# The last sequence's two adapter layers behind the MLPs: FP32 matmuls on whole operands in place of three FP32R passes on split ones

**Profile.** How to read it: one execution, slowest core, us unless ns; L and a number is a source line. 1 busy time by engine, 2 the same in 40 slices (tenths; PEclk the granted TensorE clock), 3 DMA queues, 4 the chain that set the end, 5 groups by cost and what they waited for, 6 DMA issues and landing times.

```text
span 189.7 us, 3199 instructions
## 1 busy us (share of the span) xinstructions
PE 177.0 (93%) x1105; PEld 157.3 (83%) x1105; DVE 122.2 (64%) x298; ACT 101.9 (54%) x206; POOL 50.6 (27%) x64
## 2 busy tenths in 40 slices
PE   5989999999999999999999999999999999999650
PEld 4668999988888888888888888898999999998430
DVE  2789989989744846845123874636931275589994
ACT  3386779397378471596165456093772434833210
POOL 2055472676410505304500000611200014006101
PEclk9999999999999999999999999999999999999995
DMA  3995306135420373600000000000000000000113
GB/s 111 258 346 180 114 2 221 44 97 196 133 88 3 122 223 106 199 19 0 0 0 0 0 5 0 0 5 0 0 3 0 0 0 5 0 0 3 57 55 111
DMA packets 7824, 12.84 MB, mean 68 GB/s; under 512 B 1136, under 2 KB 2176, under 8 KB 7808
## 3 DMA queue, kind: packets, MB, share of 16 engines
q1 hardware_dynamic: 7520, 12.11, 20.0%
q10 hardware_dynamic: 288, 0.52, 0.8%
HBM read 11.59 MB, written 1.05 MB: 67 GB/s over the span
## 4 chain that ended last, share of the span: by engine, by line
PE 77%; DVE 13%; ACT 3%; issue 2%; DMA 1%; SPq 1%; DVEq 0%; ACTq 0%
PE ring L987 49%; PE acc L1184 12%; PE acc L1207 11%; DVE bn L830 2%; DVE res L965 2%; DVE res L971 2%; DMA raw<-in_adapters 1%; SPq L559 1%; PE ring L1061 1%; PE ring L1078 1%; PE ring L1056 1%; ACT res L658 1%; DVE yn L850 1%; DVE act_h L818 1%; DVE mv L834 1%
## 5 line engine op out<-in xcount | busy, mean ns | idle before, releaser
L987 PE MATMUL ring<-attn,w 128*128 128x512 f32 (+1 forms) x240 | 48.8, 349 | 0.0
L911 DVE TENSOR_TENSOR hidden<-ring,hidden 128x512 fp32r<-128x512 f32 (+1 forms) x40 | 23.2, 583 | 34.7 <-ACT ring L646 34.4
L645 ACT ACTIVATE hidden<-ring,sv 128x512 fp32r<-128x512 f32 (+1 forms) x40 | 24.2, 605 | 39.2 <-PE ring L987 29.4
L987 PEld LDWEIGHTS ring<-attn,w 128*128 128x128 f32 x240 | 38.8, 189 | 5.5
L604 POOL TENSOR_TENSOR w<-raw,w 128x512 fp32r<-128x512 f32 x17 | 21.2, 1252 | 46.3 <-DVE w L795 26.7
L987 PE MATMUL ring<-cms,w 128*128 128x256 f32 (+1 forms) x144 | 25.1, 319 | 0.0
L1207 PE MATMUL acc<-hidden,w 128*128 128x256 f32 (+1 forms) x132 | 23.8, 322 | 0.0
L1184 PE MATMUL acc<-hidden,w 128*128 128x512 f32 x96 | 23.3, 390 | 0.0
L646 ACT ACTIVATE ring<-ring,sv 128x512 f32<-128x512 f32 (+1 forms) x40 | 22.9, 572 | 0.0
L987 PEld LDWEIGHTS ring<-cms,w 128*128 128x128 f32 x144 | 21.3, 190 | 1.9
L1207 PEld LDWEIGHTS acc<-hidden,w 128*128 128x128 f32 x132 | 19.5, 190 | 1.6
(11 more groups left out here) (116 smaller groups left out, 278.1 us busy)
## 6 DMA issues: line engine op xcount, KB each, us to landing
raw<-in_weights SPq DMA_DIRECT2D x23, 256.0 KB, 2.8
raw<-in_adapters SPq DMA_DIRECT2D x8, 256.0 KB, 2.7
raw<-in_adapters SPq DMA_DIRECT2D x4, 261.5 KB, 3.5
gb<-in_expert_rows SPq DMA_DIRECT2D x4, 256.0 KB, 4.7
out_x<-res SPq DMA_DIRECT2D x8, 128.0 KB, 1.8
res<-in_xs SPq DMA_DIRECT2D x3, 256.0 KB, 4.7
raw<-in_weights ACTq DMA_DIRECT2D x1, 256.0 KB, 2.7
res<-in_xs ACTq DMA_DIRECT2D x1, 256.0 KB, 2.9
```

What stands on the lines that cost most here:

```text
L645: a.activation(hi, src, ACT.Gelu, bias=bias).then_inc(done, 1)
L911: v.tensor_tensor(hidden[:, m % HID_SLOTS, LO, 0:w], ring[bank_of[("H1" if phase == 0 else "H2A", i, 0)]][:, 0:w], hidden[:, m % HID_SLOTS ...
L987: ins = t.matmul(out, l, r, start=(start and n == 0), stop=(stop and n == len(todo) - 1))
```

**Starting point.**

| | before |
|---|---|
| time, median of 3 | 191.49 us (191.39 to 191.51) |
| the profiled execution: its own time, and its span | 191.44 us, 189.7 us |
| PE busy | 177.0 us (93%) |
| DVE busy | 122.2 us (64%) |
| ACT busy | 101.9 us (54%) |
| POOL busy | 50.6 us (27%) |

**Computes.**

```python
# an adapter layer (stages 0, 2 and 3), e = the weights chosen for this sequence
h = gelu(x @ W_down[e] + b_down[e])             # 256 -> 128
y = x + h @ W_up[e] + b_up[e]                   # 128 -> 256
x = (y - mean(y)) * rsqrt(var(y) + 1e-5) * gamma[e] + beta[e]

# stage 1
attn_out = softmax((x @ Wq) @ (x @ Wk).T * V ** -0.5) @ (x @ Wv) @ Wp + bp
cms_out  = gelu(attn_out @ cW1 + cb1) @ cW2 + cb2 + one_hot(code)
modifier = gelu(concat(attn_out, cms_out) @ mW1 + mb1) @ mW2 + mb2
x = clip(x + cms_out + modifier, 0, 1)
```

**Modification.** Layers 2 and 3 of sequence 3 (D.23, U.23, D.33, U.33) use the weights as they were loaded and the inputs as they are, in FP32: two matmuls for a down product in place of six, two for an up product in place of six. Their weights adp.23 and adp.33 are no longer split. The clip of sequence 3 writes one result, the GELU runs once, and T.23 is two ScalarE operations that write FP32 rows without the up bias; GpSimd adds that bias in a new step RB.33 (two operations), and RB.23 writes to another buffer than the one that D.23 reads. The step F is divided into F and G in the list, with G directly behind F each time; in both kernels the list has the other steps in the same order. A further step ZC is defined and not in the list.

```diff
 SCHEDULE
-H2B.23 U.22 MOD.21 N.22 MOD.22 H2B.24 H2B.25 H2A.26 T.22 H2B.26 MOD.23 MOD.24 H2B.27 D.30 RB.23 MOD.25 Z.30
-Z.31 END.0 D.32 END.1 U.30 D.23 U.32 U.23 WARM.3 F.32 D.31 N.23 U.31 WARM.3 T.23 F.31 D.33 F.30 U.33 F.33
+D.22 H2B.23 U.22 MOD.21 N.22 MOD.22 H2B.24 H2B.25 H2A.26 T.22 RB.32 H2B.26 MOD.23 MOD.24 H2B.27 D.30 RB.23
+MOD.25 Z.30 Z.31 END.0 D.32 END.1 U.30 D.23 U.32 U.23 WARM.3 F.32 G.32 D.31 N.23 U.31 WARM.3 T.23 RB.33 F.31
+G.31 D.33 F.30 G.30 U.33 F.33 G.33
...
+WHOLE = """
+D.23 D.33
+"""
+
+
+def whole(i):
+
+    return f"D.{i[0]}{i[1]}" in WHOLE_OF
...
+            if kind == "RB" and i[0] == 3 and not whole(i):
+                continue
...
+    if kind in ("D", "U") and whole(i):
+        return 2 if kind == "D" else 6
...
+    def untouched(piece):
+
+        kind, i = piece
+        return whole(i) if kind == "adp" else whole((0, i)) if kind == "x" else False
...
+        def straight(i):
+
+            return i[0] == 2 and whole((3, i[1]))
...
+            if whole((l, b)):
+                return last_in(b) if l == 3 else res[:, b]
...
+        def last_in(b):
+
+            k = last_slot[b]
+            return rows_in[:, k] if k >= 0 else prob
+
+        def with_bias(i):
+
+            l, b = i
+            return yn[:, nth("N", i) % 2] if whole(i) and l != 3 else res[:, b]
+
+        def bare(i):
+            l, b = i
+            return last_in(b) if l == 3 else res[:, b]
...
-                if place_before[piece]:
+                if place_before[piece] and untouched(place_before[piece]):
+                    sp.wait_ge(pe["U"], nth("U", place_before[piece][1]))
+                elif place_before[piece]:
                     sp.wait_ge(*lo_done(place_before[piece]))
...
-                        pool.tensor_scalar(res[:, b, kf, :], res[:, b, kf, :], bcol[:, b, kf, li[l]:li[l] + 1], 1.0,
+                        pool.tensor_scalar(with_bias(i)[:, kf, :], bare(i)[:, kf, :], bcol[:, b, kf, li[l]:li[l] + 1], 1.0,
...
+                    if whole(i):
+                        a.activation(act_f[:, k % 2, :], bank("D", i)[:, 0, :], ACT.Gelu, bias=ev(b, BD[l]))\
+                            .then_inc(act["D"], 1)
+                    else:
+                        gelu_pair(act_h[:, k % 2, HI, :], bank("D", i)[:, 1, :], bank("D", i)[:, 0, :],
+                                  ev(b, BD[l]), act["D"])
...
+                    if straight(i):
+                        if last_slot[b] < 0:
+                            a.wait_ge(pe["PT"], B)
+                        for kf in range(KF):
+                            a.activation(last_in(b)[:, kf, :], turned(i, kf), ACT.Identity,
+                                         scale=ev(b, GAMMA[l] + kf), bias=ev(b, BETA[l] + kf)).then_inc(act["T_hi"], 1)
+                        continue
...
-                elif kind == "D":
+                elif kind == "D" and not whole(i):
                     k = nth("D", i)
-                    v.wait_ge(act["D"], 2 * k)
+                    v.wait_ge(act["D"], n_gelu[i])
                     v.tensor_tensor(act_h[:, k % 2, LO, :], bank("D", i)[:, 1, :], act_h[:, k % 2, HI, :].bitcast(F32),
...
+                    if straight(i):
+                        continue
...
                     v.wait_ge(dve["z"], z_count(b, kf))
+                    if whole((2, b)):
+                        v.tensor_scalar(z, z, 0.0, 1.0, ALU.max, ALU.min).then_inc(dve["z_clip"], 1)
+                        continue
...
+                    if whole(i):
+                        t.wait_ge(*landed(("adp", i)))
+                        kfs = range(KF) if l != 2 else sorted(range(KF), key=lambda kf: z_count(b, kf))
+                        for n, kf in enumerate(kfs):
+                            if l == 0:
+                                t.wait_ge(*landed(("x", b)))
+                            elif l == 2:
+                                t.wait_ge(*clipped(b, kf, "clip"))
+                            else:
+                                t.wait_ge(act["T_hi"], KF * (nth("T", (2, b)) - 1) + kf + 1)
+                            ins = t.matmul(o, adapter(i, HI)[:, kf * P:(kf + 1) * P], layer_in(l, b, HI)[:, kf, :],
+                                           start=(n == 0), stop=(n == KF - 1))
+                        ins.then_inc(pe["D"], 1)
+                        continue
...
-                    if l == 3:
+                    if l == 3 and not whole(i):
...
-                            t.matmul(up(i, tt)[:, kf * P:(kf + 1) * P], res[:, b, kf, tt * P:(tt + 1) * P],
+                            t.matmul(up(i, tt)[:, kf * P:(kf + 1) * P], with_bias(i)[:, kf, tt * P:(tt + 1) * P],
                                      ident[:, :], is_transpose=True, start=(kf == 0 and (tt == 0 or wide(i))), stop=False)
-                    t.wait_ge(act["D"], 2 * k - 1)
+                    if whole(i):
+                        t.wait_ge(act["D"], n_gelu[i])
+                        for tt in range(TT):
+                            ins = t.matmul(up(i, tt), act_f[:, k % 2, tt * P:(tt + 1) * P],
+                                           adapter(i, HI)[:, KF * P:KF * P + V], start=False,
+                                           stop=(wide(i) or tt == TT - 1))
+                            if wide(i) and tt == 0:
+                                ins.then_inc(pe["U0"], 1)
+                        ins.then_inc(pe["U"], 1)
+                        continue
+                    t.wait_ge(act["D"], n_gelu[i] - 1)
```

More of the change, by code:

```diff
@@ L58 @@
 H2B.05 H2B.06 A.3 MOD.05 H2B.07 H1.10 Z.11 MOD.06 Z.10 Z.01 MOD.07 Z.00 H1.11 H1.12 RB.20 H1.13 w.19 H1.14
-CMS.10 CMS.11 CMS.12 H1.15 adp.32 D.20 CMS.13 U.20 adp.22 CMS.14 H2A.12 N.20 H1.16 H1.17 RB.21 D.21 T.20
+CMS.10 CMS.11 CMS.12 H1.15 adp.32 D.20 CMS.13 U.20 adp.22 CMS.14 H2A.12 N.20 H1.16 H1.17 RB.21 D.21 T.20 RB.30
 H2A.14 U.21 CMS.15 N.21 CE.1 adp.31 CMS.16 CMS.17 H2A.13 H2A.11 adp.33 H2A.10 H2A.20 H2B.10 H2B.11 RB.22
-H2B.12 H2B.13 MOD.10 H2A.16 T.21 H2A.23 H2B.14 MOD.11 MOD.12 H2A.21 H2A.17 H2A.15 H2B.15 H2B.16 MOD.13 H2B.17
-H2A.22 MOD.14 H2B.20 Z.20 MOD.15 MOD.16 H2B.21 Z.21 MOD.17 H2A.24 H2B.22 H2A.25 H2A.27 adp.23 MOD.20 D.22
-H2B.23 U.22 MOD.21 N.22 MOD.22 H2B.24 H2B.25 H2A.26 T.22 H2B.26 MOD.23 MOD.24 H2B.27 D.30 RB.23 MOD.25 Z.30
-Z.31 END.0 D.32 END.1 U.30 D.23 U.32 U.23 WARM.3 F.32 D.31 N.23 U.31 WARM.3 T.23 F.31 D.33 F.30 U.33 F.33
+H2B.12 H2B.13 MOD.10 H2A.16 T.21 RB.31 H2A.23 H2B.14 MOD.11 MOD.12 H2A.21 H2A.17 H2A.15 H2B.15 H2B.16 MOD.13
+H2B.17 H2A.22 MOD.14 H2B.20 Z.20 MOD.15 MOD.16 H2B.21 Z.21 MOD.17 H2A.24 H2B.22 H2A.25 H2A.27 adp.23 MOD.20
+D.22 H2B.23 U.22 MOD.21 N.22 MOD.22 H2B.24 H2B.25 H2A.26 T.22 RB.32 H2B.26 MOD.23 MOD.24 H2B.27 D.30 RB.23
+MOD.25 Z.30 Z.31 END.0 D.32 END.1 U.30 D.23 U.32 U.23 WARM.3 F.32 G.32 D.31 N.23 U.31 WARM.3 T.23 RB.33 F.31
+G.31 D.33 F.30 G.30 U.33 F.33 G.33
 """
-PLAIN = ("x", "mn", "w", "BC", "MN", "Y", "S", "E", "V", "PT", "A", "CB", "CE", "END", "WARM")
+PLAIN = ("x", "mn", "w", "BC", "MN", "Y", "S", "E", "V", "PT", "A", "CB", "CE", "END", "WARM", "ZC")
 SPLITS = """
@@ L150 @@
 ROWS_OF = {word: line.split()[0] for line in ROWS_ON.splitlines() for word in line.split()[1:]}
+WHOLE_OF = set(WHOLE.split())
 LAST_OF = {word: line.split()[0] for line in LAST_ON.splitlines() for word in line.split()[1:]}
@@ L244, in build @@
     for piece in PIECES:
+        if untouched(piece):
+            continue
         hi, lo = splitter(piece)
@@ L247, in build @@
         counts["lo", lo] = lo_count[piece] = counts.get(("lo", lo), 0) + 1
-    adp_pieces = [i for k, i in PIECES if k == "adp"]
+    adp_pieces = [i for k, i in PIECES if k == "adp" and not whole(i)]
     slot_user = [None] * ADP_SLOTS + [("Y", max(range(B), key=lambda b: nth("Y", b))),
@@ L279, in build @@
         prob = sb("prob", [P, TT, S])
+        rows_in = sb("rows_in", [P, max(1, sum(whole((3, b)) for b in range(B)) - 1), KF, S])
+        act_f = sb("act_f", [P, 2, S])
         probT = sb("probT", [P, 2, TT, S], F32R)
@@ L337, in build @@
                ("BC", "D", "U", "N", "T", "MN", "Y", "V", "max", "E", "PT", "A", "hidden", "CE", "z", "z_hi", "z_clip",
-                "z_lo", "F", "N_rows", "centred", "T_full", "CE_res", "F_nmr")}
-        act["F"], pool_gamma, pool_f = sem("act_F"), sem("pool_F_gamma"), sem("pool_F")
+                "z_lo", "G", "N_rows", "centred", "T_full", "CE_res", "F_nmr", "zc_hi", "zc_clip", "zc_lo", "G_gamma",
+                "G_both")}
+        act["F"], pool_gamma, pool_g = sem("act_F"), sem("pool_G_gamma"), sem("pool_G")
         dve_var, pool_rstd = sem("dve_variance"), sem("pool_rstd")
@@ L348, in build @@
         act_first = sem("act_first_gelu")
+        n_gelu, n_rest, n_low = {}, {}, {}
+        for kind, i in ORDER:
+            if kind == "D":
+                n_gelu[i] = max(n_gelu.values(), default=0) + (1 if whole(i) else 2)
+                n_rest[i] = max(n_rest.values(), default=0) + (0 if whole(i) else 1)
+            if kind == "T":
```

(136 more changed lines are left out.)

2 lines of the change are left out of this document (removed).

**Outcome.** Change in run time: -1.0%.

| | before | after |
|---|---|---|
| time, median of 4 | 191.48 us (191.39 to 191.51) | 189.51 us (189.26 to 189.59) |
| the profiled execution: time, span | 191.44, 189.7 us | 189.26, 187.5 us |
| busy PE, DVE, ACT, POOL | 177.0, 122.2, 101.9, 50.6 us | 175.9, 119.4, 100.6, 49.1 us |

The ratio is 0.9897, with a 95% interval of 0.9881 to 0.9912: about 1% faster, and inside the predicted range.

What follows compares the result with a forecast made beforehand. The prediction took VectorE to bound the end behind T.23: 2.3 us removed from its chain, about 0.5 us given back on TensorE, so -1.8 us, from 191.49 to 189.7 us, with a range of 188.7 to 191.0 us.

Steps and rivals of the forecast that it cites:

- VectorE bounds the end behind T.23.: Tail of the kernel: VectorE's chain from T.23's full rows (178.64) to U.33's statistics (184.50) sets the end, TensorE finishing at 183.28.
- 2.3 us of VectorE's chain fall away: 1.98 us in T.23 and 0.34 us in D.33.: VectorE's tail chain: T.23's full rows and low parts (1.98 us) and D.33's residual (0.34 us) go, saving 2.3 us.
- Nothing is gained further ahead, since TensorE is busy there and VectorE waits for it.: Ahead of the tail: removed low parts and second GELUs count for nothing, as VectorE waits for TensorE there.
- Two FP32 matmuls cost 1.2 us, so D.23 and U.23 add about 0.3 us each to the serial path, 0.4 to 0.6 us given back.: TensorE at D.23 and U.23: an FP32 matmul costs about four passes, six passes took 0.91 us; 0.4 to 0.6 us lost.
- TensorE is done with U.33 near 182.3, about when VectorE is free at 182.2.: Handover at U.33: TensorE finishes near 182.3, VectorE is free at 182.2 (184.50 - 2.3), so it costs little.
- The sum.: Whole kernel: -2.3 + 0.5 = -1.8 us, from 191.49 to 189.7 us.
- The strongest case for the other side: FP32 matmuls at 1.0 us each: D.23 and U.23 add over 2 us, TensorE bounds the tail, 192.3 us; slower: chance 0.07.

**Why the prediction was right, and which term of it missed.**

The main cause of the gain is VectorE's own load behind the last statistics of sequence 1's final layer. In the old kernel VectorE spent 178.64 to 180.62 us on full rows and low parts of T.23 and 0.34 us on the low part of D.33's GELU, and took up the last normalization of sequences 1 and 0 only around them; so the statistics of U.33 began at 184.50, though TensorE had finished U.33 at 183.28. Without that work they began at 182.33. Three runs show it. With five operations that nobody waits for, 2.07 us in all, given to VectorE in the same places, and the new TensorE path kept, the kernel took 191.23 us, against 191.48 before and 189.51 after the change: 0.25 us short of the old time, as the operations are 0.25 us short of the old 2.32 us. With the last layer alone changed it took 189.62 us, with D.23 and U.23 alone 191.46. TensorE's own path from T.23 to the end of U.33, 5.54 us before and 4.77 us after the change, had to become shorter too for the gain to be kept, since its old end at 183.28 lies 0.95 us behind 182.33; how much of the gain would be left without that no run tried.

Point by point:

- **"VectorE bounds the end behind T.23."** Right. VectorE was busy in 3.72 of the 4.00 us from 178 to 182 in both kernels, and in both the statistics of U.33 followed directly on the normalization before them.
- **"2.3 us of VectorE's chain fall away: 1.98 us in T.23 and 0.34 us in D.33."** Right to 0.15 us. The first normalization began 1.96 us earlier and the residual's 0.34 us went, but GpSimd's new bias step ran at the same moment as VectorE's scale and shift of sequence 1's last rows, and that step took 1.02 in place of 0.88 us. 1.96 + 0.34 - 0.14 = 2.16 us, and the statistics came 184.50 - 182.33 = 2.17 us earlier.
- **"Nothing is gained further ahead, since TensorE is busy there and VectorE waits for it."** Right in the outcome, and only in part in the reason. With D.23 and U.23 alone in FP32 the medians were 191.46 and 191.48 us and the statistics of U.33 began at 184.51 and 184.50, though splits, a clip and a GELU had gone from there too. But in the old kernel VectorE was not waiting just ahead of the statistics of U.32: TensorE was done at 172.02, and the low part of D.23 kept VectorE until 172.16. With this work gone VectorE waited 0.77 us for TensorE, which had become 0.11 us later by the FP32 product. The small gain that lay open there and the cost cancelled; that is partly luck.
- **"Two FP32 matmuls cost 1.2 us, so D.23 and U.23 add about 0.3 us each to the serial path, 0.4 to 0.6 us given back."** This is the term that missed, in its size and in its place. It took eight passes at 0.15 us, the average over six passes (0.91 / 6). The pair took 1.02 us in D.23 and 1.03 in U.23, against 0.91 and 0.95 before, and from the start of D.23 to the start of D.31 TensorE needed 4.01 in place of 3.75 us: 0.26 us more, about half of what was forecast. Nor did it lengthen the path that set the time. TensorE next had to wait for VectorE's low part of D.31's GELU, 0.82 us before and 0.57 us after the change, and that wait took the 0.26 us up; the statistics of U.23 did not move (173.31 and 173.26). Why a FP32 matmul costs less than four passes of the average is not shown. Its weight loads could be the reason: each FP32R pass has a load of its own and each FP32 matmul showed two, so in D.23 six loads became four, busy for 0.82 us before and 0.74 us after. The Trainium skill, "FP8 and Floating Point Precision", TensorE Precision Notes, has a true FP32 product as four passes through the array. The records here show two for each matmul, so they neither confirm nor contradict that count; by their time, one 128x256 FP32 matmul is about half of 1.02 us.
- **"TensorE is done with U.33 near 182.3, about when VectorE is free at 182.2."** Right: 182.48 and 182.33. VectorE needs only the first token tile of U.33 to begin its statistics, so there was no gap. TensorE's side had little to spare, since GpSimd's bias took 1.39 us instead of the expected 0.94 and held the transposes of U.33 back until 180.96.
- **The sum.** -1.8 us was forecast, and the medians differ by 1.97 us. That the forecast is so near is in part luck, as misses offset each other: about 0.5 us of TensorE cost that never reached the end, against 0.14 us by which GpSimd's bias stretched the VectorE step, and about 0.2 us between the profiled executions and the medians. The profiled executions differ by 191.44 - 189.26 = 2.18 us, which is the 2.17 us of the trace; the median of the changed kernel lies 0.25 us above its profiled execution, and no trace here says where those 0.25 us are. With only the last layer changed the same VectorE step took 1.33 us and the profiled execution 189.67 us; that other executions of the changed kernel met this longer form is possible and not shown.

The strongest case for the other side, FP32 matmuls of 1.0 us each and a time of 192.3 us, fell with the 1.02 us for two.

**What to carry to other kernels.**

Find the engine that releases the last step, and ask what it does in between that only serves a number format: here 2.3 us of rounding remainders and second copies stood in line ahead of work of other sequences. Replacing three FP32R passes by one FP32 matmul is worth it where the engine that makes the split parts sets the time, and was worth nothing further ahead, where TensorE had finished only 0.14 us before VectorE and became 0.11 us slower by the exchange. Price the new matmul from a measured one and from start to start, since busy times of groups that overlap add up to too much (0.72 + 0.40 us stood for 0.95 us here), and ask whether the engine that pays has a wait ahead that takes the cost up; when work moves to GpSimd, look at which VectorE operation it will run beside.

**What the hardware showed beyond the expected.**

GpSimd's bias step and VectorE's scale-and-shift, both on SBUF, were each longer when they ran side by side. Alone the VectorE pair takes 0.88 us and the GpSimd pair 0.94 us. Side by side they took 1.02 and 1.39 us in the changed kernel, and 1.33 and 1.09 us with the last layer alone changed, where they began at nearly the same distance from each other (0.02 and 0.04 us). With the bias on ScalarE VectorE was back at 0.88 us. In the run with the VectorE work put back, VectorE's extra operations, which read two SBUF inputs as well, were already running when GpSimd's bias began: each of the four kept its 0.48 us, and GpSimd's first bias operation took 0.92 us in place of 0.48. So where VectorE was ahead, GpSimd alone paid. The Trainium skill, "SBUF — State Buffer", Who interferes with whom, says that a VectorE instruction with two SBUF inputs contends with a GpSimd instruction that reads SBUF; this pair is of that kind (the centred rows and the shift rows both come from SBUF), and the runs agree. The page calls this an exclusive lock, and says of VectorE's two-port modes that the engine which issues second is fully blocked. The pairs here grew by 0.14 to 0.45 us, less than one operation of 0.48 us, and which engine paid more changed from kernel to kernel; whether a single operation was blocked wholly or slowed stays open.
